# Two token blocks instead of one share the stage in which the weights are quantized

**Trace summary.** The page is one execution under the profiler, slowest core; times in us unless marked ns, Lnnn a source line. Parts: engine busy times, 40 slices in busy tenths (PEclk is TensorE's granted clock), DMA queues, the critical chain, the costliest instruction groups (busy, mean ns, idle before and its releaser), DMA issues.

```text
span 2477.3 us, 31212 instructions
## 1 busy us (share of the span) xinstructions
PE 2384.1 (96%) x10800; PEld 1950.8 (79%) x10800; DVE 1771.2 (71%) x2717; ACT 958.2 (39%) x1238; POOL 8.9 (0%) x16
## 2 busy tenths in 40 slices
PE   4889999999999996999999999999799999999999
PEld 3568888888888885888888888888588888888887
DVE  7973434343343434688888888889899999999995
ACT  5652323233332323677677777777500000000000
POOL 0000000000000000000000000000000000000000
PEclk9899999999999998999999999999899999999999
DMA  4221111110211016020111111111622211222210
GB/s 145 79 90 60 53 34 53 34 64 23 70 53 51 34 34 237 26 69 34 51 38 47 51 34 51 47 38 51 225 69 85 81 67 60 76 76 76 76 64 21
DMA packets 102165, 162.49 MB, mean 66 GB/s; under 512 B 11634, under 2 KB 44914, under 8 KB 101874
## 3 DMA queue, kind: packets, MB, share of 16 engines
q1 hardware_dynamic: 51490, 105.44, 12.3%
q10 hardware_dynamic: 50640, 56.63, 7.0%
HBM read 111.71 MB, written 50.33 MB: 65 GB/s over the span
## 4 chain that ended last, share of the span: by engine, by line
PE 88%; DVE 7%; ACT 2%; DMA 1%; issue 1%; SPq 1%; ACTq 0%; POOL 0%; DVEq 0%; POOLq 0%
PE slot L1111 18%; PE ex L1267 9%; PE ex L1269 9%; PE ex L1268 9%; PE pj L1121 9%; PE plane L1231 8%; PE plane L1235 8%; PE plane L1233 8%; PE slot L1161 3%; PE code L1215 2%; PE slot L1087 1%; PE slot L1150 1%; DVE lead_in L987 1%; PE slot L1140 0%; DVE top L931 0%
## 5 line engine op out<-in xcount | busy, mean ns | idle before, releaser
L1267 PE MATMUL ex<-ew_hi,hb 128*128 128x512 f32 x1024 | 402.3, 393 | 17.1 <-DVE ew_lo L1010 13.6
L1231 PE MATMUL plane<-rw_hi,hb 128*128 128x512 f32 x1024 | 406.8, 397 | 12.2 <-ACT plane L623 12.2
L1111 PE MATMUL slot<-y_hi,wgu 128*128 128x512 f32 x1024 | 403.9, 394 | 8.7 <-ACT wpj L506 8.3
L1268 PE MATMUL ex<-ew_hi,hb 128*128 128x512 f32 x1024 | 401.2, 392 | 0.0
L1269 PE MATMUL ex<-ew_lo,hb 128*128 128x512 f32 x1024 | 401.2, 392 | 0.0
L1111 PE MATMUL slot<-y_lo,wgu 128*128 128x512 f32 x1024 | 400.9, 391 | 0.0
L1235 PE MATMUL plane<-rw_lo,hb 128*128 128x512 f32 x1024 | 400.1, 391 | 0.0
L1233 PE MATMUL plane<-rw_hi,hb 128*128 128x512 f32 x1024 | 399.7, 390 | 0.0
L987 DVE SCALAR_TENSOR_TENSOR lead_in<-code_in,wts 128x1024 bf16<-128x1024 bf16 x256 | 311.4, 1216 | 1.3 <-ACT wts L657 0.2
L779 DVE TENSOR_TENSOR hid<-gate,slot 128x512 f32<-128x512 f32 x128 | 88.0, 688 | 261.7 <-ACT gate L515 261.6
L656 ACT ACTIVATE wts<-lead_in 128x512 f32<-128x512 f32 x32 | 20.2, 632 | 600.2 <-DVE lead_in L987 584.6
(11 more groups left out here) (114 smaller groups left out, 3277.0 us busy)
## 6 DMA issues: line engine op xcount, KB each, us to landing
hb<-h_scratch SPq DMA_DIRECT2D x34, 512.0 KB, 3.5
h_scratch<-ht ACTq DMA_DIRECT2D x64, 256.0 KB, 3.1
hb<-h_scratch ACTq DMA_DIRECT2D x30, 512.0 KB, 3.8
q_raw<-in_w_ffn SPq DMA_DIRECT2D x24, 512.0 KB, 3.4
x_mix<-in_x SPq DMA_DIRECT2D x8, 1024.0 KB, 5.4
x_scratch<-x_res ACTq DMA_DIRECT2D x8, 1024.0 KB, 4.4
rraw<-in_rwT SPq DMA_DIRECT2D x8, 1024.0 KB, 10.7
lead_scratch<-lead SPq DMA_DIRECT2D x32, 256.0 KB, 2.1
```

What stands on the lines that cost most here:

```text
L1111: last = mm(slot[s % 2][:, g, :], wgu[:, c, r * P:(r + 1) * P], y[:, c, :], start=(c == 0 and v == 0), stop=(c == DC - 1 and v == 1))
L1231: mm(plane[b][:, :, :], hb[:, u, c, 0, :], rw_hi[:, w, c, o], start=False, stop=False, skip_group_check=True)
L1267: mm(ex[e][:, :], hb[:, u, c, 0, :], ew_hi[:, e, c, :], start=(c == 0), stop=False)
L1268: mm(ex[e][:, :], hb[:, u, c, 1, :], ew_hi[:, e, c, :], start=False, stop=False)
```

**Timings so far.**

| | before |
|---|---|
| device time, median of 3 runs | 2478.79 us (2478.44 to 2478.81) |
| the profiled execution | 2479.12 us, span 2477.3 us |
| TensorE busy over the span | 2384.1 us, 96% |
| VectorE busy | 1771.2 us, 71% |
| ScalarE busy | 958.2 us, 39% |
| TensorE share of the chain that ended last | 88% |
| mean granted clock | 0.984 |

**Task.**

```python
def ternary_quant(w_fp32, g=64):
    w = w_fp32.astype(jnp.bfloat16)
    w_g = w.reshape(-1, g)
    scale = jnp.clip(jnp.mean(jnp.abs(w_g), axis=-1, keepdims=True), 1e-08, None)
    q = jnp.clip(jnp.round(w_g / scale), -1, 1)
    w_hat = (q * scale).reshape(w.shape)
    return w + jax.lax.stop_gradient(w_hat - w)

def reference(...):
    # layer 0
    y = jnp.einsum('bct,bcd->bdt', x, weights[subjects])        # 64x64 per sample
    gu = jnp.einsum('bsd,hd->bsh', y, ternary_quant(w_gate_up)) # hidden size 2048
    gate, up = jnp.split(gu, 2, axis=-1)
    hn = rms_norm(jax.nn.silu(gate) * up)
    x = x + jnp.einsum('bsh,dh->bsd', hn, ternary_quant(w_proj))
    # layer 1
    H = x @ W.T + scaling * (x @ A[idx].T) @ Bm[idx].T
    probs = softmax((H @ router_w.T + router_b).reshape(T, O, E))
    w, sel = top_k(probs, 2)                                    # normalized
    c = zeros((T, E)).at[t_idx, sel].add(w)
    x = x + einsum('te,teo->to', c, H @ expert_w.T + expert_b)
```

**Patch.** Block 1 joins block 0 in the stage that quantizes. Its chunks' gate and up products run two chunks behind block 0's, from activations `y1_hi`, `y1_lo`, which lie where `wc_hi` and `wc_lo` are written later. The products' results go into a ring of six chunks, `hid1`; the first ten chunks are stored to DRAM and read back. When block 0's last chunk is done, block 1's last two chunks follow, and then a pass of its own takes block 1's high and low parts, sums of squares and projections, in the order 10 to 14, 0 to 9, 15, with block 0's transposes, adapter and linear layer woven into it. The loop over blocks begins at 2. The sample matrices of blocks 0 and 1 are gathered ahead of everything else on their queue, the first weight units are issued from ScalarE's queue, block 0's mix comes after one quantized unit instead of three, and the split of the linear layer's weights moves from the start to the beginning of the second block's pass.

```diff
+RING = 6
+AHEAD = 2
+GU_ORDER = []
+FIRST = ["q0", "mix0@0", "mix1@0", "q1"]
+def quant_at(j):
+    if j < 2:
+        return [2 * j + 2, 2 * j + 3]
+    return units_of(j + 2) if j + 2 < HC else []
+def quant_before(j):
+    if j < 2:
+        return [1] if j == 0 else [3]
+    return quant_at(j - 1)
+for _j in range(HC):
+    FIRST.append(f"gu{_j}@0")
+    GU_ORDER.append((0, _j))
+    FIRST += [f"q{k}" for k in quant_at(_j)]
+    if _j == 1:
+        FIRST += ["mix0@1", "mix1@1"]
+    if _j >= AHEAD:
+        FIRST.append(f"gu{_j - AHEAD}@1")
+        GU_ORDER.append((1, _j - AHEAD))
+SECOND = ["ss"] + [f"gu{_j}" for _j in range(HC - AHEAD, HC)] + ["t0", "t1", "xa", "h0", "h1"]
+GU_ORDER += [(1, _j) for _j in range(HC - AHEAD, HC)]
+REST = ["mix0", "mix1", "ss"]
+for _j in range(HC):
+    REST.append(f"gu{_j}")
+    REST += FRONT_AT.get(_j, ())
 TAIL = ["ss", "t0", "t1", "xa", "h0", "h1"]
+KEPT = list(range(HC - RING, HC - 1))
+SECOND_ORDER = KEPT + list(range(HC - RING)) + [HC - 1]
+def second_slot(p):
+    if p == HC - 1:
+        return (HC - 1) % RING
+    return KEPT[p % len(KEPT)] % RING
 def use(i, name):
     if isinstance(i, int):
-        if i == 0:
+        if i < 2 and f"{name}@{i}" in FIRST:
+            n = FIRST.index(f"{name}@{i}")
+        elif i == 0:
             n = FIRST.index(name)
+        elif i == 1:
+            n = len(FIRST) + SECOND.index(name)
         elif i == NBLK:
-            n = len(FIRST) + (NBLK - 1) * len(REST) + TAIL.index(name)
+            n = len(FIRST) + len(SECOND) + (NBLK - 2) * len(REST) + TAIL.index(name)
         else:
-            n = len(FIRST) + (i - 1) * len(REST) + REST.index(name)
+            n = len(FIRST) + len(SECOND) + (i - 2) * len(REST) + REST.index(name)
         return n, n
-    base = len(FIRST) - len(REST) + REST.index(name)
+    base = len(FIRST) + len(SECOND) - 2 * len(REST) + REST.index(name)
     return i * len(REST) + base, base
-assert len(REST) % 2 == 0 and len(FIRST) % 2 == 0
+def gu_count(i, j):
+    return GU_ORDER.index((i, j)) if isinstance(i, int) and i < 2 else i * HC + j
+def first_block(i):
+    return isinstance(i, int) and i == 0
+assert len(REST) % 2 == 0 and len(FIRST) % 2 == 0 and len(SECOND) % 2 == 0
...
@@ -130,6 +173,10 @@
         group_mean = sb("group_mean", [P, P], BF16, pa)
         wgu = sb("wgu", [P, DC, 2 * HID], F32R, pa)
         wpj = sb("wpj", [P, HC, D], F32R, pa)
+        py = ExitStack()
+        y1_hi = sb("y1_hi", [P, DC, BLK], F32R, py)
+        y1_lo = sb("y1_lo", [P, DC, BLK], F32R, py)
+        py.close()
         wc_hi = sb("wc_hi", [P, DC, D], F32R, pa)
...
+        hid1 = sb("hid1", [P, RING, BLK], F32, pa)
         y_hi = sb("y_hi", [P, DC, BLK], F32R, pa)
         y_lo = sb("y_lo", [P, DC, BLK], F32R, pa)
...
+            def keep_hid(j):
+                sp.wait_ge(drained, use(1, f"gu{j}")[0] + 1)
+                sp.dma_start(hid_dram[j], hid1[:, j % RING, :]).then_inc(hid1_out[j % RING], 16)
+            def fetch_hid(r):
+                p = len(KEPT) + r
+                sp.wait_ge(hid1_out[r % RING], 16 * (r // RING + 1))
+                sp.wait_ge(lo_ready, HC + r + 1)
+                sp.wait_ge(sq_ready, HC + r + 1)
+                sp.dma_start(hid1[:, second_slot(p), :], hid_dram[r]).then_inc(hid1_in[second_slot(p)], 16)
             sp.dma_start(subject_i[:, :], idx7).then_inc(subject_in, 16)
-            for k in range(NU):
-                if k >= 3:
-                    sp.wait_ge(q_in, 2 * (k - 2))
+            sp.wait_ge(dconst, 2)
+            sp.wait_ge(subject_in, 16)
+            gather_mix(0, mixw, mixw_in)
+            sp.dma_start(x_res[:, :, :], one(XB, 1)).then_inc(xmix1_in, 16)
+            gather_mix(1, mixw1, mixw1_in)
+            sp.dma_start(hid1[:, RING - 2, :].rearrange("p (c n) -> p c n", c=DC),
+                         AT.rearrange("(c p) n -> p c n", p=P)).then_inc(raw_small, 16)
+            sp.dma_start(hid1[:, RING - 1, :], Bt).then_inc(raw_small, 16)
+            sp.dma_start(idx_i[:, :], idx6).then_inc(small_in, 16)
+            sp.dma_start(scal_sb[:, :], scal).then_inc(small_in, 16)
+            for k in range(3, NU):
+                sp.wait_ge(q_in, 2 * (k - 2))
                 sp.dma_start(q_raw[:, k % 3, :], w_ffn[k]).then_inc(qraw_in[k % 3], 16)
-                if k == 2:
-                    sp.dma_start(x_mix[:, :, :], one(XB, 0)).then_inc(xmix_in, 16)
-                    sp.dma_start(hid[:, 0, :].rearrange("p (c n) -> p c n", c=DC),
-                                 AT.rearrange("(c p) n -> p c n", p=P)).then_inc(raw_small, 16)
-                    sp.dma_start(hid[:, 1, :], Bt).then_inc(raw_small, 16)
-                    sp.dma_start(x_res[:, :, :], WcT.rearrange("(c p) n -> p c n", p=P)).then_inc(raw_small, 16)
-                    sp.dma_start(idx_i[:, :], idx6).then_inc(small_in, 16)
-                    sp.dma_start(scal_sb[:, :], scal).then_inc(small_in, 16)
-                    sp.wait_ge(dconst, 1)
-                    sp.wait_ge(subject_in, 16)
-                    gather_mix(0)
+                if k == 9:
+                    sp.wait_ge(drained, use(1, "mix1")[0] + 1)
+                    sp.dma_start(x_mix[:, :, :], WcT.rearrange("(c p) n -> p c n", p=P)).then_inc(raw_small, 16)
+                    sp.dma_start(x_res[:, :, :], one(XB, 0)).then_inc(xres_in, 16)
+                for j in range(HC - RING):
+                    if k == units_of(j + RING)[0]:
+                        keep_hid(j)
+            for r in range(3):
+                fetch_hid(r)
             sp.wait_ge(w_lo_ready, 3)
-            sp.dma_start(x_res[:, :, :], one(XB, 0)).then_inc(xres_in, 16)
-            with sp.Fori(1, NBLK) as i:
+            sp.dma_start(x_mix[:, :, :], one(XB, 2)).then_inc(xmix_in, 16)
+            gather_mix(2, mixw, mixw_in)
+            for r in range(3, HC - RING):
+                fetch_hid(r)
+            with sp.Fori(3, NBLK) as i:
...
+                nc.scalar.activation(b_hi[:, :], hid1[:, RING - 1, :], ACT.Copy).then_inc(w_hi_ready, 1)
+            def linear_weights():
                 act.wait_ge(raw_small, 48)
-                nc.scalar.activation(wc_hi[:, :, :], x_res[:, :, :], ACT.Copy).then_inc(w_hi_ready, 1)
-                nc.scalar.activation(a_hi[:, :, :], hid[:, 0, :].rearrange("p (c n) -> p c n", c=DC), ACT.Copy).then_inc(w_hi_ready, 1)
-                nc.scalar.activation(b_hi[:, :], hid[:, 1, :], ACT.Copy).then_inc(w_hi_ready, 1)
+                act.wait_ge(filled, use(1, f"gu{HC - 1}")[0] + 1)
+                nc.scalar.activation(wc_hi[:, :, :], x_mix[:, :, :], ACT.Copy).then_inc(w_hi_ready, 1)
             def mix(i):
+                y = y1_hi if isinstance(i, int) and i == 1 else y_hi
                 for u in range(2):
                     n, s = use(i, f"mix{u}")
                     act.wait_ge(filled, n + 1)
-                    nc.scalar.activation(y_hi[:, 2 * u:2 * u + 2, :], slot[s % 2][:, :, :], ACT.Copy)\
+                    nc.scalar.activation(y[:, 2 * u:2 * u + 2, :], slot[s % 2][:, :, :], ACT.Copy)\
                         .then_inc(act_half, 1)
                 n, s = use(i, f"gu{j}")
...
+                if isinstance(i, int) and i < 2:
+                    k = gu_count(i, j)
+                    if k >= 2:
+                        act.wait_ge(drained, use(GU_ORDER[k - 2][0], f"gu{GU_ORDER[k - 2][1]}")[0] + 1)
+                else:
+                    k = j
                     act.wait_ge(drained, (use(i, f"gu{j - 2}")[0] if j >= 2 else use(i, "mix0")[0]) + 1)
-                nc.scalar.activation(gate[:, j % 2, :], slot[s % 2][:, 0, :], ACT.Silu).then_inc(gate_ready, 1)
+                nc.scalar.activation(gate[:, k % 2, :], slot[s % 2][:, 0, :], ACT.Silu).then_inc(gate_ready, 1)
...
+                    act.wait_ge(proj_done, i * HC + (j - 1))
+                nc.scalar.activation(hid_hi[:, j % 2, :], h, ACT.Copy).then_inc(hi_ready, 1)
+                if not (first_block(i) and j == 0):
+                    act.wait_ge(ss_ready, i * HC + j)
...
-                if not (isinstance(i, int) and j < 2):
-                    act.wait_ge(proj_done, i * HC + (j - 1))
-                nc.scalar.activation(hid_hi[:, j % 2, :], hid[:, j % 2, :], ACT.Copy).then_inc(hi_ready, 1)
-                if not (isinstance(i, int) and j == 0):
-                    act.wait_ge(ss_ready, i * HC + j)
-                nc.scalar.activation(sq[:, :], hid[:, j % 2, :], ACT.Square).then_inc(sq_ready, 1)
+                high_and_square(i, j, hid[:, j % 2, :])
+            def second_hidden(p):
...
                 act.dma_start(one(X1B, i), x_res[:, :, :]).then_inc(x1_stored, 16)
-            for k in range(3):
-                quant_in(k)
+            act.dma_start(q_raw[:, 0, :], w_ffn[0]).then_inc(qraw_in[0], 16)
+            act.dma_start(x_mix[:, :, :], one(XB, 0)).then_inc(xmix_in, 16)
+            for k in range(1, 3):
+                act.dma_start(q_raw[:, k, :], w_ffn[k]).then_inc(qraw_in[k], 16)
```

(192 more changed lines are left out.)

18 lines of the change are left out of this document (13 added, 5 removed).

**Effect.** Change in run time: +0.61%.

| | before | changed |
|---|---|---|
| device time, median | 2478.61 us (2478.01 to 2478.81) | 2492.85 us (2492.18 to 2494.94) |
| the profiled execution | 2479.12 us, span 2477.3 | 2494.94 us, span 2493.1 |
| TensorE busy | 2384.1 us | 2384.3 us |
| start of block 2's mix | 282.10 us | 296.63 us |

The changed kernel is slower: ratio 1.0061, 95% interval 1.0048 to 1.0073, 14.2 us. TensorE's busy time is the same, so the loss lies in its idle time. In the two profiled executions, which are 15.8 us apart, 14.5 us of it is there when block 2's mix starts.

A forecast was written before the change was run, and what follows sets the result against it. VectorE was taken to pace the stage before, TensorE's work and slot waits after. Stage 19 plus start 4 minus pass 9 gave 14 us, cut to 12 for the clock: 2467 us, range 2455 to 2480.

The forecast's parts named there:

- VectorE sets the pace of the stage before the change: Quantizing stage, 48 to 161 us: VectorE busy 105.8 of 113 us, TensorE 90.0, so VectorE paces it at 18.8 us per two chunks.
- Two chunks of both blocks take 22.9 us, six pairs 137 us, so that 19 us are gained: Stage: 20 us of TensorE work plus slot waits per two chunks; 137 us instead of 113, while 44 us disappear later.
- The first product comes 9 us earlier, but chunk 2 as early as before, so that a mix of 4 us is gained at the start: Start: VectorE then carries block 1's mix, so chunk 2 begins near 48 us as before; mostly that mix, 4 us, is gained.
- The separate pass gives back 9 us, as TensorE waits there for ScalarE and VectorE: Block 1's projection pass: TensorE waits for its last product, the linear weights' split, and ScalarE and VectorE; 9 us lost.
- A clock below full lengthens the denser stage: Stage: a granted clock below full would lengthen it, so 12 us was taken off instead of the summed 14.
- The rival forecast: Lower clock makes two chunks 25.7 us, stage gains 3; late read-backs cost the pass 6 more: 2487 us; slower's chance 0.12.

**Why the prediction was wrong.**

The change was forecast to make the kernel 12 us faster, 2467 us; it made it 14.2 us slower, 2492.85 us. "The stage" is the stretch from block 0's product 2 to its product 14, in which the weights are quantized; "the pass" is the one from block 0's product 15 to block 2's mix, in which the changed kernel forms block 1's high and low parts and projections.

**The main cause: TensorE's queue stood behind ScalarE's magnitudes of the second unit of every even chunk.** While the weights are quantized, TensorE takes its work in program order, and once in every two chunks it waited 3.3 us (the first time 4.2), 20.5 us in six pairs, for magnitudes that ScalarE made only behind the silu, high part and square of the same chunk. The wait was there before the change, with the same 20.5 us, and cost nothing that the runs resolve: VectorE was busy 103.5 of 110.1 us, and making the magnitudes earlier in the kernel before left it at 2477.5 us (ratio 1.0000, 0.9991 to 1.0010). With a second block's products behind the wait, it came onto the chain. Making the magnitudes one chunk earlier in the changed kernel took the stage from 153.3 to 139.1 us and the kernel from 2492.85 to 2475.9 us, level with the kernel before (ratio 0.9993, 0.9983 to 1.0002). The Trainium skill's page "PSUM — Partial Sum Buffer", section "Engine vs sequencer instructions", says that matmuls start and complete in program order; the trace agrees, as block 1's products started at 88.26 us, behind the unit's matmul at 88.02, though the VectorE operation that empties their slot had ended at 86.8 us.

Point by point:

- *VectorE sets the pace of the stage before the change: right.* It was 94% busy, and with TensorE's waits for magnitudes taken away there the stage took 109.2 us instead of 110.1.
- *Two chunks of both blocks take 22.9 us, six pairs 137 us, so that 19 us are gained: wrong; this is the step that failed.* (From 113 to 137 us with 44 us moved is 20 us gained, not 19; that is a slip of 1 us.) The stage took 153.3 us, 25.6 for a pair. I counted waits for PSUM slots but put the one for the second unit's magnitudes at nothing, without a reason; it is TensorE's largest wait in the stage in the trace of the kernel before, 20.5 us in all. The stage grew by 43.2 us, from 110.1; the 12 products moved into it are worth 12 x 3.63 = 43.6 us. So it absorbed 0.4 us of them, not 19. With the wait taken away a pair took 23.2 us, 20.8 of work and 2.4 of idle time, near the estimate's 22.9, which is 20 and 2.9: the rest of the term was right.
- *The first product comes 9 us earlier, but chunk 2 as early as before, so that a mix of 4 us is gained at the start: the first part right, the second wrong by 5 us.* VectorE's product of chunk 0 came at 26.6 us instead of 35.9, 9.4 us earlier, but its product of chunk 2 at 58.3 us instead of 53.8. The mix that moved is worth 3.8 us, so the start lost 0.7 us. With the loads of units 3 and 4 and the copy of unit 2 put forward, the product of chunk 2 came at 57.2 us, so those two explain 1.1 us at most. VectorE's load there fits (23.5 of the 28 us from 22 to 50); it was not isolated, and the rest stays open.
- *The separate pass gives back 9 us, as TensorE waits there for ScalarE and VectorE: right in its mechanism, but one part was missing and it was too small by 5.6 us.* In the pass the changed kernel needs 75.9 us and the kernel before 112.3, so 36.4 us were saved, where 13 products (47.2 us) and a mix (about 3.8 us) had left: 14.6 us given back. TensorE's waits for low parts grew from 0.8 to 10.2 us, 9.4 of it. The other 5.2 are busy time: it was 65.7 us at a granted clock of 0.96, and 62.4 at 1.00 with magnitudes, stores and start all changed, so some 3 us went with the clock; the rest was not traced. The part I had not counted is that ScalarE issues block 0's four stores (2.3 us, and the wait for VectorE ahead of them) in front of the next high part, twice. With the stores two chunks later and nothing else changed the waits fell to 4.5 us, the pass to 68.2 us and the kernel to 2486.2 us. The Trainium skill's page "Perfetto Trace Analysis", section "What "DMA-bound" means", says that the profiled window on an issuing engine's track is the making of descriptors, not data movement. The trace agrees: ScalarE issued four stores from 268.75 to 271.07 us and began its high part at 271.18, while the stores landed 2.4 to 3.5 us after their issue, the last of them after that high part had begun.
- *A clock below full lengthens the denser stage: small.* The stage ran at 0.94, and without the waits for magnitudes at 1.00, where TensorE's busy time was 2.8 us lower (124.5 instead of 127.3).
- *The rival forecast, 2487 us by a lower clock in the stage and chunks read back late in the pass: near in time, for other reasons.* Two chunks took 25.6 us, near the 25.7 named, but with waits and only 2.8 us by the clock, so that this nearness is luck. No wait of TensorE, ScalarE or VectorE in the pass is put down to a transfer.

The sum of the parts closes: product 2 comes 4.5 us later, the stage is 43.2 longer, chunks 14 and 15 are 3.2 longer and the pass is 36.4 shorter, which is 14.5 us, the shift of block 2's mix. The 50.9 us by which everything ahead of the pass grew is all that the moved work is worth (47.2 + 3.8 = 51.0): the stage was to absorb 19 us of it and absorbed 0.4, and what is left as the loss is what the pass gave back. With the magnitudes, the stores and the start changed together the kernel took 2471.1 us, 7 below the kernel before (ratio 0.9972, 0.9959 to 0.9984), so the idea was worth a little once its waits were gone. Apart the three had given 17, 6.7 and 2.2 us, the last within its interval of nothing; that is 25.9 us, and together they gave 21.8. The start's change did its 0.8 us between the products of chunks 0 and 2 in that kernel too, but in the profiled execution chunk 0 came 2.7 us late, with a longer first mix and a granted clock of 0.72 at the first products; why stays open.

**What to carry to other kernels.**

When work is put into a stage because another engine sets the pace there, list every wait of the engine that gets the work, including those that cost nothing now: each that stands ahead of the new work in program order can come onto the chain with it, as the 20.5 us did here. Check what the producer of each such wait does in front of it, and move that first. An engine that issues transfers between two steps of a chain makes the chain wait for the issue as well; put the issue behind the step.

**What the runs showed of the hardware.**

TensorE's granted clock in the stage rose when its long waits were broken up, but their length alone did not set it. In the changed kernel TensorE waited up to 4.2 us at a time there, and the granted clock was 0.94; with no wait over 1.0 us it was 1.00 over the whole 139.1 us. In the kernel before, with the same six waits of up to 4.2 us, it was 0.86. With the magnitudes made earlier there it was 0.95, the longest wait 2.3 us, and the time stayed, since another engine set the pace.

Two waits of the same 3.26 us in the changed kernel ended differently. After the one that ended at 88.02 us the unit's two matmuls took 0.59 us, at a clock of 1.00 from 88 to 92 us. After the one that ended at 189.21 us they took 1.01 us, as below, and the clock was 0.64 from 189 to 193 us, a mix of its two levels. So the level did not follow from that single wait.

```profile
189.21 1.01 PE L1265 MATMUL slot<-q_mag,group_mean 128*128 128x512 bf16 x2 [3.26 <-ACT q_mag L578]
```
